# Transposes before the slot's projections on TensorE, and their copies behind the slot's exponentials on ScalarE

**Profile.** How to read it: one execution, slowest core, us unless ns; L and a number is a source line. 1 busy time by engine, 2 the same in 40 slices (tenths; PEclk the granted TensorE clock), 3 DMA queues, 4 the chain that set the end, 5 groups by cost and what they waited for, 6 DMA issues and landing times.

```text
span 1182.3 us, 26064 instructions
## 1 busy us (share of the span) xinstructions
PE 1083.2 (92%) x9264; PEld 876.9 (74%) x9264; DVE 762.5 (64%) x1888; ACT 811.9 (69%) x2584; POOL 518.9 (44%) x563
## 2 busy tenths in 40 slices
PE   2988999999989999899999999899998999999876
PEld 1877877888768787786778877687777878877554
DVE  7787667766765666757766576765666566565543
ACT  2777776776576676766668677776678658677644
POOL 4444444545343444444445354444445435344423
PEclk9999999999999999999999999999899999999988
DMA  9010000000000000000000000000000000000000
GB/s 283 2 62 21 2 1 5 1 2 7 5 1 12 2 1 6 1 13 1 1 5 2 13 1 2 5 7 7 1 5 2 7 2 1 1 7 2 1 6 6
DMA packets 12773, 15.15 MB, mean 13 GB/s; under 512 B 3140, under 2 KB 11080, under 8 KB 12648
## 3 DMA queue, kind: packets, MB, share of 16 engines
q10 hardware_dynamic: 4064, 8.36, 2.2%
q1 hardware_dynamic: 8584, 5.13, 1.6%
HBM read 12.18 MB, written 1.31 MB: 11 GB/s over the span
## 4 chain that ended last, share of the span: by engine, by line
PE 65%; ACT 15%; DVE 13%; issue 6%; DMA 0%; POOL 0%; POOLq 0%; ACTq 0%; DVEq 0%
PE o_bank L1033 12%; PE s_bank L990 11%; PE t_bank L1005 10%; PE pa L943 8%; ACT prob L528 8%; PE y_bank L1051 6%; PE pb L943 5%; DVE nmax L689 4%; ACT pT L541 3%; PE pa L951 3%; PE pb L1117 2%; PE pb L951 2%; DVE qk_lo L760 2%; ACT qk_hi L553 2%; DVE x_st L754 1%
## 5 line engine op out<-in xcount | busy, mean ns | idle before, releaser
L438 POOL TENSOR_TENSOR prob<-prob,rinv 128x512 f32<-128x512 f32 (+2 forms) x448 | 430.8, 982 | 620.5 <-DVE rinv L697 620.4
L528 ACT ACTIVATE prob<-s_bank,nmax 128x256 f32<-128x256 f32 (+2 forms) x832 | 384.3, 473 | 283.0 <-DVE nmax L689 244.6
L689 DVE TENSOR_REDUCE nmax<-s_bank 128x2 f32<-128x512 f32 (+1 forms) x384 | 246.5, 684 | 115.4 <-PE s_bank L990 113.7
L541 ACT ACTIVATE pT<-t_bank 128x512 f32<-128x512 f32 (+1 forms) x448 | 228.7, 573 | 29.8 <-PE t_bank L1005 29.4
L1005 PE MATMUL t_bank<-ident,prob 128*128 128x128 f32 (+2 forms) x1664 | 221.6, 275 | 1.0 <-ACT pT L541 0.8
L1033 PE MATMUL o_bank<-pT,val_buf 128*64 128x256 f32 x1280 | 173.8, 392 | 25.8 <-ACT pT L541 25.4
L1005 PEld LDWEIGHTS t_bank<-ident,prob 128*128 128x128 f32 (+2 forms) x1664 | 190.6, 143 | 8.8 <-issue 3.9
L528 ACT ACTIVATION_READ_ACCUMULATOR prob<-s_bank,nmax 128x1 f32 (+1 forms) x832 | 169.0, 203 | 0.0
L697 DVE RECIPROCAL rinv<-rsum 128x2 f32<-128x2 f32 (+1 forms) x448 | 71.6, 162 | 143.4 <-ACT prob L528 141.2
L760 DVE TENSOR_TENSOR qk_lo<-pa,qk_hi 128x512 fp32r<-128x512 f32 x155 | 107.1, 691 | 56.9 <-ACT qk_hi L553 56.9
L1033 PEld LDWEIGHTS o_bank<-pT,val_buf 128*64 128x64 f32 x1280 | 77.6, 136 | 78.5 <-ACT pT L541 40.1
(11 more groups left out here) (227 smaller groups left out, 1899.8 us busy)
## 6 DMA issues: line engine op xcount, KB each, us to landing
wo<-in_w_o ACTq DMA_DIRECT2D x1, 1600.0 KB, 24.1
xs<-in_x SPq DMA_DIRECT2D x8, 160.0 KB, 2.3
second_buf<-in_w_main ACTq DMA_DIRECT2D x2, 640.0 KB, 4.4
out<-o_sb SPq DMA_DIRECT2D x8, 160.0 KB, 1.9
second_buf<-in_w_ctx ACTq DMA_DIRECT2D x1, 960.0 KB, 16.2
second_buf<-in_w_rem ACTq DMA_DIRECT2D x2, 480.0 KB, 5.5
ctx_in<-in_ctx SPq DMA_DIRECT2D x8, 96.0 KB, 2.0
val_buf<-in_w_main ACTq DMA_DIRECT2D x1, 640.0 KB, 4.3
```

The source lines that it names most:

```text
L438: pool.tensor_tensor(p, p, r, ALU.mult).then_inc(sems["norm_ready"], 1)
L528: last = act.activation(prob[0:min(q, P), i % RING, t * k:t * k + k], s_bank[i % 2][0:min(q, P), t * TOK:t * TOK + k], ACT.Exp, bias=nmax[ ...
L541: act.activation(pT[:, i % RINGT, :, 0:q], src, ACT.Copy).then_inc(sems["pT_ready"], 1)
L689: dve.tensor_reduce(nmax[:, i % RINGT, :], s_bank[i % 2][:, :].rearrange("p (t k) -> p t k", t=2)[:, :, 0:k], AX.X, ALU.max, negate=True). ...
```

**Timings so far.**

| what | value |
|---|---|
| time, median of 3 runs | 1186.86 us (1186.85 to 1196.29) |
| profiled execution, its own time | 1184.23 us |
| profiled execution, span | 1182.3 us |
| TensorE matmul busy (PE) | 1083.2 us, 92% of the span |
| ScalarE busy (ACT) | 811.9 us, 69% |
| VectorE busy (DVE) | 762.5 us, 64% |
| GpSimd busy (POOL) | 518.9 us, 44% |
| chain that ended last | PE 65%, ACT 15%, DVE 13%, issue 6% |

**Reference program.**

```python
def cross_attention(x, ctx, wq, wk, wv, wo, bo):              # x (8, 256, 160), HEADS = 20, DHEAD = 64
    q = einsum('bne,ef->bnf', x, wq)   ; k = einsum('bme,ef->bmf', ctx, wk) ; v = einsum('bme,ef->bmf', ctx, wv)
    scores = einsum('bhnd,bhmd->bhnm', q, k) * SCALE
    attn = softmax(scores, axis=-1)
    out = einsum('bhnm,bhmd->bhnd', attn, v)
    return einsum('bnf,fe->bne', out, wo) + bo

x = cross_attention(ln(x, g1, be1), ln(x, g1, be1), wq1, wk1, wv1, wo1, bo1) + x    # "self"
x = cross_attention(ln(x, g2, be2), context, wq2, wk2, wv2, wo2, bo2) + x           # "cross"
x = geglu_ff(ln(x, g3, be3), w_ff1, b_ff1, w_ff2, b_ff2) + x                        # "ff"
# second block, 8 heads of 20: attention over the context ("enc") and over the tokens ("ca"), then Wout, bias, residual
```

**Modification.** On TensorE the transposes of the slot before move from behind the slot's fills to directly behind the values product. On ScalarE the `pT` copies move from the head of the slot after to directly behind the exponentials: a slot now copies the transposes of the slot before it, not of the slot two before. No instruction is added or removed, and the values product still stands two slots after the scores.

```diff
             for i, slot in enumerate(SLOTS):                     # ScalarE
-                for u in SLOTS[i - 2].units if i >= 2 else ():
-                    take_pT(u)
                 for u in slot.units:
                     exps(u)
+                for u in SLOTS[i - 1].units if i >= 1 else ():
+                    take_pT(u)
                 for bank_name, name, b in slot.fills:
                     take_fill(bank_name, name, b)
...
                 if ended is not None:                            # TensorE, behind scores(slot.units[0])
                     values(ended)
+                for u in SLOTS[i - 1].units if i >= 1 else ():
+                    transposes(u)
                 for bank_name, name, b in slot.fills:
                     fill(bank_name, name, b)
-                for u in SLOTS[i - 1].units if i >= 1 else ():
-                    transposes(u)
                 if ended is not None:
                     project(ended)
```

**Outcome.** Run time went up by 2.8%.

| kernel | median of the timed runs | lowest to highest |
|---|---|---|
| before | 1189.13 us | 1186.85 to 1196.29 us |
| after | 1224.37 us | 1223.4 to 1226.05 us |

The changed kernel is slower: the ratio to before is 1.0285, with a 95% interval of 1.0251 to 1.0318. The profiled executions have spans of 1182.3 and 1221.4 us, 39.1 us apart; the one of before, 1184.23 us, is faster than each of its timed runs, so this distance is a little larger than that of the medians, 35.2 us.

What follows compares the result with a forecast made beforehand. Two close limits: TensorE's 5.45 us round and a ScalarE-VectorE loop of 4.85 us, growing to about 6. About 170 us delay, less 80 slack and 10 hidden, leaves about +80; less 37.5, about +43: 1230 us, range 1170 to 1275.

Steps and rivals of the forecast that it cites:

- a longer loop of ScalarE and VectorE: Loop from exponentials through qk_hi, qk_lo and next maxima back to exponentials: two pT copies, about 1.1 us, would lengthen it.
- VectorE's late work ends later: VectorE after qk_hi: it ends 1.1 us later in 155 query and key copies, about 170 us of delay.
- slack takes up part of it: At the maxima, which waited 113.7 us for scores in 110 slots: an estimated 80 us absorb delay.
- hidden by later scores: At the exponentials: of the remaining 90 us, perhaps 10 us hide because the next scores start later than the exponentials end.
- the loop grows from 4.85 to about 6 us: ScalarE and VectorE loop, qk_hi to qk_hi: two pT copies of 573 ns push it past TensorE's 5.45 us full-slot round.
- the values product's wait for pT, 37.5 us, is gained in full: On TensorE: the values product no longer waits for copies behind the last slot's fill copies; all 37.5 us gained.

**Why the prediction was right.**

The prediction said slower, 1230 us (1170 to 1275), by a longer loop of ScalarE and VectorE. Before took 1189.13 us, after 1224.37 us: +35.2 us where +43 had been forecast. The direction and the loop are borne out; that the size came out so close is in part luck, as is shown below.

**The main cause.** Every slot's two copies from PSUM to pT, 572 ns each, now stand on ScalarE between the exponentials and the copy that opens the split of a query or key projection (qk_hi). VectorE's half of that split (qk_lo) waits for it, and the next slot's row maxima stand behind qk_lo in VectorE's program order, so the copies lengthen a loop: exponentials, pT copies, qk_hi, qk_lo, maxima, exponentials. With the pT copies shortened to 209 ns and every order of the changed kernel kept, the time fell by 54.6 us, to 1169.8 us, while the same shortening in the kernel before returned only 26.2 us: 28.4 us go with the new place. The changed order is 35 us behind with full copies and 5.6 us behind with short ones. With only the query and key copies put back ahead of the pT copies, the changed kernel took 1198.6 us: 25.8 us returned. The granted clock is no rival: at mean granted clocks of 0.971 to 0.973, timed runs of the kernel before took 1189.0 to 1192.9 us, and those of the changed kernel, at 0.971 to 0.975, 1223.4 to 1226.1 us.

**That VectorE's late work ends later and that slack takes up part of it: right as a mechanism, and the two terms came near.** The wait of qk_lo for qk_hi rose from 57.7 to 194.7 us. The prediction took 155 copies at 1.1 us, 170 us; the rise is 137 us. It took 80 us of slack at the maxima; their wait for scores fell from 113.7 to 32.5 us, by 81 us. As both are sums over waits, not lengths of the chain, their difference is not a time of the kernel, and the forecast was made of just such differences. With the measured sizes in it (137 less 81, less the 10 us that it took as hidden by later scores and that no run measured, less 36.5 us of the wait for pT) the same sum would give about +10 us, not +35. The delay at qk_lo was put 33 us too high, and new waits of TensorE, 46.7 us in all, were left out: the two errors go opposite ways.

The Trainium skill, "Perfetto Trace Analysis", section "Tensor Engine Instruction (MATMUL, LD_WEIGHTS)", calls ScalarE and VectorE strict FIFO engines, unlike TensorE, which can pull weight loads ahead. The trace agrees for VectorE: in the chain after the change qk_lo runs from 596.24 us for 0.69 us, a small instruction follows it for 0.10, and the maxima start at 597.17 us.

**That the loop grows from 4.85 to about 6 us, past TensorE's round of 5.45 us: right in direction, and the place was not foreseen.** In the very pair of slots from which the 4.85 us were read, the time from qk_lo to qk_lo went from 4.73 to 5.69 us, by 0.96 us where 1.1 had been forecast. In a full slot TensorE's round is even a little shorter after the change, 5.38 us from scores to scores:

```profile
659.10 0.90 PE s_bank L990 x12
...
664.48 0.91 PE s_bank L990 x12
```

and TensorE still runs through such slots without waiting. But the loop is the longer round here too. The maxima, which before waited 0.7 to 0.9 us for scores in each such slot, now wait for none and follow one another every 5.57 to 5.58 us:

```profile
661.29 1.28 DVE L689 TENSOR_REDUCE nmax<-s_bank 128x2 f32<-128x512 f32 x2
...
666.87 1.28 DVE L689 TENSOR_REDUCE nmax<-s_bank 128x2 f32<-128x512 f32 x2
```

So they fall further behind the start of their scores, from about 2.0 us to about 2.8 us over five slots, and the row of such slots ends before TensorE has to wait. The loss is where TensorE does wait, above all in the first periods, in which ScalarE and VectorE also split weights: of 39.1 us between the two profiled spans, 25.9 us lie before the first output (372.6 to 398.6 us), and only 3.2 to 3.3 us in each of the steps from the second output to the fifth. With short copies in both kernels the first outputs are 0.4 us apart. A single pair of rounds, 6 against 5.45 us, did not say that.

**That the values product's wait for pT, 37.5 us, is gained in full: this step failed.** The wait vanished (1.0 us after), but it was not gained. TensorE got new waits that are larger: 25.5 us more for exponentials (23.1 to 48.6 us) and 21.2 us in the output projection for oT, which VectorE copies behind the later maxima. The second was not in the prediction at all.

**What the prediction left out.** It gave TensorE's half of the change no cost. Alone, with ScalarE's order as before, the moved transposes took 1233.1 us, 3.6% more than before: the fills end later, ScalarE waits for them (qk_hi 63.2 us for the fills of line 943, 14.0 before), its pT copies come behind those fill copies, and the values product waits 72.5 us. Alone, ScalarE's half took 1245.4 us, 4.6% more, and its pT copies waited 56.5 us for transposes that still stood behind the fills (29.4 before). Each half removes a wait that the other would bring, so neither half's loss adds to the other's: together they cost 2.9%. Moving one copy of the two back to the slot's head gave 1217.8 us; half the copies in the loop was not half the loss, and the values product then waited 48.4 us for the other half.

**What stays open.** With the query and key copies first the kernel still stands 0.66% above before (0.34 to 0.98%), and with short copies the orders differ by 5.6 us. In the first of these the other fill copies still stood behind the pT copies (GpSimd waited 42.7 us for the feed-forward's, 10.0 before); what that cost was not separated. The transposes cost more directly behind the values product, as two rows show, before and then after:

```profile
L1005 PE MATMUL t_bank<-ident,prob 128*128 128x128 f32 (+2 forms) x1664 | 221.6, 275 | 1.0 <-ACT pT L541 0.8
```

```profile
L1005 PE MATMUL t_bank<-ident,prob 128*128 128x128 f32 (+2 forms) x1664 | 237.8, 286 | 4.1 <-POOL prob L438 4.0
```

That is 16.2 us of busy time. The mean of one is 283 to 288 ns in every run with TensorE's new order and 275 to 278 ns in every run with the old one. But the first fill behind them got shorter (1.15 to 0.95 us in the chain), so what the order itself costs was not separated. Nor was the last batch's end, 48.90 to 53.65 us from the seventh output to the last. There the mean granted clock of TensorE, which alternates between 1.2 and 2.4 GHz, is lower after the change, 0.72 against 0.83, at busy shares of 81 against 77%; no run isolated what lowered it:

```profile
1130.70:1179.60 48.90, 37.46 (x250) 26.23 (x250) 18.72 (x57) 23.42 (x79) 15.21 (x20) 0.83 0.01 4
```

```profile
1164.60:1218.70 54.10, 43.62 (x250) 31.39 (x250) 19.27 (x57) 23.64 (x79) 15.80 (x21) 0.72 0.01 4
```

(Columns: stretch, its length, busy time of PE, PEld, DVE, ACT and POOL with instructions, granted clock, DMA share, GB/s; before, then after.)

**What to carry to other kernels.**

Where several engines walk the same list of slots in program order, an instruction's place matters by the loops that it stands in, not by the wait that it ends: write down for each place the round from slot to slot, with every engine's work between, and compare it with the bottleneck engine's round, slot kind by slot kind. Here the same shortening of 1.14 us of copies to 0.42 us returned 26.2 us where they stood at the head of ScalarE's slot and 54.6 us where they stood in front of the one copy that VectorE waits for. Ending a wait of 37.5 us on the bottleneck engine made this kernel 35 us slower, since the move that ended it made a round elsewhere longer; and a move made of two halves is not priced by its halves: alone they cost 3.6 and 4.6%, together 2.9%.

**What was not expected of the hardware.**

The busy time of TensorE's matmuls rose from 1083.2 to 1107.0 us with the same 9264 instructions, while its weight loads stayed at 876.9 and 877.8 us and the kernel got slower; read alone, 92 and 91% of the span would say that TensorE is as full as before. The Trainium skill, "Perfetto Trace Analysis", section "Identifying the Most-Contended Engine", advises to judge how close TensorE is to its roofline by MFU, the share of its peak that the useful work reaches, and by the busy share of its weight loads, and not by that of its matmuls. The trace agrees for the weight loads: that share fell from 74 to 72% of the span.

A ScalarE copy out of PSUM took 612 ns for 512 columns and 209 ns for 32: the difference, 403 ns over 480 columns, is 0.84 ns a column, and leaves about 180 ns that do not shrink with the size. Cutting the copies to a sixteenth of their columns therefore saved only two thirds of their time.
